# The front's bf16 transposes moved to DMA, and copies over bank pairs on ScalarE

**Profiler page.** The page is one execution under the profiler, slowest core; times in us unless marked ns, Lnnn a source line. Parts: engine busy times, 40 slices in busy tenths (PEclk is TensorE's granted clock), DMA queues, the critical chain, the costliest instruction groups (busy, mean ns, idle before and its releaser), DMA issues.

```text
span 1058.8 us, 22349 instructions
## 1 busy us (share of the span) xinstructions
PE 797.1 (75%) x7447; PEld 511.7 (48%) x7541; DVE 926.8 (88%) x1734; ACT 719.7 (68%) x798; POOL 658.9 (62%) x653
## 2 busy tenths in 40 slices
PE   6999999999975666666667667666667766667798
PEld 5878878787754233333333333333333333334797
DVE  4788889889876899999999999999999999997343
ACT  2462453345234599988988988999898998997120
POOL 4324223222311198988988988898898898898200
PEclk9999999999987589888988988988887798896899
DMA  8000000000000676767656655665665665656600
GB/s 264 26 5 7 11 11 0 10 10 0 1 1 20 171 109 121 118 113 119 124 107 117 123 112 112 124 116 108 117 121 107 120 120 109 120 109 114 76 40 40
DMA packets 303176, 88.69 MB, mean 84 GB/s; under 512 B 290566, under 2 KB 301084, under 8 KB 303132
## 3 DMA queue, kind: packets, MB, share of 16 engines
q1 hardware_dynamic: 302928, 88.12, 42.2%
q10 hardware_dynamic: 204, 0.02, 0.0%
HBM read 12.34 MB, written 2.10 MB: 14 GB/s over the span
## 4 chain that ended last, share of the span: by engine, by line
DVE 30%; issue 28%; PE 6%; DVEq 1%; DMA 0%; POOL 0%; SPq 0%; POOLq 0%; ACT 0%
DVE s_score L1686 17%; DVE s_score L1694 11%; PE ps L1374 2%; PE ps L1333 1%; PE ps L1637 1%; PE ps L1384 1%; PE ps L1660 1%; PE ps L1358 0%; DVE qT L1460 0%; DVE qT L1474 0%; DVEq L1684 0%; DMA qT<-x_all 0%; DVE s_stats L1464 0%; POOL s_rstd L1517 0%; DVE s_rz L1701 0%
## 5 line engine op out<-in xcount | busy, mean ns | idle before, releaser
L1733 ACT ACTIVATE s_prob<-s_score,s_bias,sq_tile 128x2048 uint8<-128x2048 f32 x256 | 536.0, 2094 | 61.2 <-POOL s_bias L1751 58.7
L1760 POOL TENSOR_SCALAR s_pT<-v1T 128x2048 bf16<-128x2048 uint8 x256 | 486.0, 1899 | 22.6 <-PE ps L1660 1.4
L1637 PE MATMUL ps<-kT,v1T 128*128 128x512 bf16 x938 | 340.3, 443 | 205.2 <-DVE s_score L1694 190.6
L1694 DVE TENSOR_SCALAR_CACHE_REDUCE s_score<-ps,s_smax 128x1024 f32<-128x1024 f32 x256 | 327.8, 1280 | 1.1 <-PE ps L1637 1.1
L1686 DVE TENSOR_SCALAR_CACHE_REDUCE s_score<-ps 128x1024 f32<-128x1024 f32 x256 | 312.3, 1220 | 4.1 <-PE ps L1637 3.9
L1637 PEld LDWEIGHTS ps<-kT,v1T 128*128 128x128 bf16 x1024 | 63.1, 100 | 350.5 <-DVE s_score L1694 344.9
L1660 PEld LDWEIGHTS ps<-w,s_pT 128*128 128x128 bf16 x4096 | 148.7, 100 | 83.7 <-issue 36.4
L1660 PE MATMUL ps<-w,s_pT 128*128 128x16 bf16 x4096 | 145.6, 172 | 3.5 <-POOL s_pT L1760 3.5
L1751 POOL TENSOR_SCALAR s_bias<-s_smax,sq_tile 128x1 f32<-128x1 f32 x256 | 67.7, 265 | 57.0 <-DVE s_score L1694 35.1
L1176 POOL TENSOR_SCALAR f_var_q<-f_mv 128x2 f32<-128x2 f32 x8 | 1.8, 222 | 121.5 <-DVE f_mv L862 121.5
L1733 ACT ACTIVATION_READ_ACCUMULATOR s_prob<-s_score,s_bias,sq_tile 128x1 f32 x256 | 47.8, 187 | 0.0
(11 more groups left out here) (177 smaller groups left out, 1153.2 us busy)
## 6 DMA issues: line engine op xcount, KB each, us to landing
v1T<-qT SPq DMA_DIRECT2D x32, 128.0 KB, 2.9
v1T<-s_prob SPq DMA_TRANSPOSE x256, 3.0
ctx<-in_ctx SPq DMA_DIRECT2D x8, 256.0 KB, 2.7
qT<-in_L_ffn_w SPq DMA_DIRECT2D x2, 1024.0 KB, 7.0
gu<-in_L_ffn_gate_up_proj SPq DMA_DIRECT2D x4, 512.0 KB, 6.3
qT<-x_all SPq DMA_DIRECT2D x16, 128.0 KB, 5.6
out<-qT SPq DMA_DIRECT2D x4, 512.0 KB, 2.6
x_all<-in_x SPq DMA_DIRECT2D x1, 1792.0 KB, 12.1
```

What stands on the lines that cost most here:

```text
L1637: last = pe.matmul(bank((SA[at.k % 2], SB)[half] + n), q_tile[:, at.slot(), at.head() // 2, at.head() % 2, :], keep["kT"][:, at.head() // ...
L1694: dve.tensor_scalar(score[:, n, HALF:ROWS], both(SB), 1.0, smax[:, n, 0:1], ALU.mult, ALU.max, accum_out=smax[:, n, 1:2]).then_inc(max_b, 1)
L1733: act.activation(prob[:, at.k % NP, :], score[:, n, :], ACT.Exp, bias=bias[:, n:n + 1], scale=sq_tile[:, at.slot(), 0, at.head():at.head() ...
L1760: pool.tensor_scalar(pT[:, v.k % NV, :, :].rearrange("p (w j) q -> p w j q", j=2), words[:, v.k % NW, :].bitcast(U8).rearrange("p (w q j) ...
```

**Starting point.**

| what | value |
|---|---|
| median of 3 runs | 1060.74 us |
| profiled execution, its time / its span | 1060.52 / 1058.8 us |
| one step of the front in the steady loop | about 37 us |
| 150 to 250 us: TensorE, VectorE, ScalarE, GpSimd busy | 95.1, 86.4, 41.3, 29.4 us of 100 |
| granted TensorE clock, 150 to 250 us / 300 to 320 us | 1.00 / 0.82 of full |
| bf16 transposes on TensorE per step (hidden, queries, keys, normed rows) | 1.2 + 1.1 + 1.1 + 0.4 us |
| VectorE per step: halves of key features, key-values, attended | 2 x 0.65, 4 x 0.30, 4 x 0.30 us |
| ScalarE per step: copies out of the transposes | 0.4 + 2 x 0.59 + 2 x 0.58 + 2 x 0.59 us |
| GpSimd per step: masked values | 2 x 1.09 us |

**Reference program.**

```python
k_prime = relu(einsum('bhnd,fd->bhnf', k, Wkf)) * mask
kv  = einsum('bhnf,bhne->bhfe', k_prime, v)
qkv = einsum('bhmf,bhfe->bhme', q_prime, kv)
x = x + (qkv / (q_prime . k_sum + 1e-8)) @ Wo.T + bo
h = gelu(bit_linear(rms_norm(layernorm(x)), w1))     # 1024 wide
x = x + bit_linear(h, w2)                            # both inputs rounded to 8 bit
q, k, v = fq(layernorm(x) @ Wq + bq), fq(ctx @ Wk + bk), fq(ctx @ Wv + bv)
attn = fq_unsigned(softmax(q k^T))                   # the part after the front
```

**Patch.** The SyncE queue issues DMA transposes for the normed rows (`zq`), the query and key blocks (`qn`, `k3`) and the hidden integers (`hq`); the transposes on TensorE and their copies on ScalarE are gone. `kp`, `kv` and `on` are now written by ScalarE alone, each over both banks of a pair; the masked values `v2` move from GpSimd to ScalarE. The query loads for the next part wait for all query and key transposes.

```diff
+            for l in range(G + 2):
+                a, b = l - 1, l - 2
+                if l + 1 < G:
+                    sp.wait_ge(ctx_turned, l + 1)
+                    sp.dma_start(ctx[:, :, :], ctx_rows[:, TPG * (l + 1):TPG * (l + 2), :]).then_inc(ctx_in, 16)
+                if 0 <= a < G:
+                    sp.wait_ge(zq_made, a + 1)
+                    if a:
+                        sp.wait_ge(h_mm, TPG * a)
+                    turned(zqT[:, :, :, :].rearrange("p i c q -> p (i c) q").bitcast(U16),
+                           zq[:, :, :].rearrange("p i d -> p (i d)"), z_turned)
+                if 0 <= b:
+                    sp.wait_ge(qn_made, b + 1)
+                    for i in range(TPG):
+                        turned(qT[:, :, TPG * b + i, :].bitcast(U16), qn[:, i].rearrange("p h q -> p (h q)"),
+                               q_turned[i])
+                if l < G:
+                    sp.wait_ge(k3_made, l + 1)
+                    for i in range(TPG):
+                        c = GR * l + P * i
+                        turned(keep["kT"][:, :, c:c + P].bitcast(U16), k3[:, i].rearrange("p h q -> p (h q)"),
+                               k3_turned[i])
+                if 0 <= a < G:
+                    for i in range(TPG):
+                        sp.wait_ge(hq_made, TPG * a + i + 1)
+                        if a:
+                            sp.wait_ge(w2_mm, TPG * (a - 1) + i + 1)
+                        turned(hqT[:, i, :, :].bitcast(U16), hq[:, i, :], h_turned[i])
 
             sp.wait_ge(made, MADE + PADDED + 1)
-            sp.wait_ge(q_evac, TPG)
+            for i in range(TPG):
+                sp.wait_ge(q_turned[i], 16 * G)
+                sp.wait_ge(k3_turned[i], 16 * G)
             sp.wait_ge(q_step, 4)
...
-            def hidden_turned(a, i):
-
-                due(pe, hq_made, TPG * a.n + i + 1)
-                for b in range(FC):
-                    last = pe.transpose(bank16(HIDDEN + i)[:, b * P:b * P + P], hq[:, i, b * P:b * P + P],
-                                        identb[:, :])
-                last.then_inc(h_turned, 1)
...
-                        due(pe, h_evac, TPG * a.n + i + 1)
+                        due(pe, h_turned[i], 16 * a.n + 16)
...
-                        act.activation(kp[:, i, 0:512], bank((PAIR0, PAIR1)[i]), ACT.Relu).then_inc(kp_evac_a, 1)
+                        due(act, v0_evac, TPG * l.n + i + 1)
+                        for n in range(2):
+                            act.mul(v2[:, i, :, n, :], v0[:, i, :, :].rearrange("p (j h) e -> p j (h e)", h=2),
+                                    own_mask[:, bass.ds(TPG * l.n + i, 1), n:n + 1].rearrange("p a b -> p (a b)")
+                                    ).then_inc(v2_made, 1)
+                        due(act, kp_mm, KC * (TPG * l.n + i) + KC)
+                        act.activation(kp[:, i, :], both((PAIR0, PAIR1)[i]), ACT.Relu).then_inc(kp_evac, 1)
...
-            def key_features(l, i):
-                due(dve, kp_mm, KC * (TPG * l.n + i) + 2)
-                dve.tensor_scalar(kp[:, i, 512:1024], bank((PAIR0, PAIR1)[i] + 1), 0.0, None, ALU.max
-                                  ).then_inc(kp_evac_d, 1)
```

More of the change, by code:

```diff
@@ L327, in front @@
         zq = sb("zq", [P, TPG, D], BF16)
-        zqT = sb("zqT", [P, KC, GR], BF16)
+        zqT = sb("zqT", [P, TPG, KC, P], BF16)
         zs = sb("zs", [P, 4, TPG])
@@ L356, in front @@
         y_turned, y_evac, q0_mm, q0_evac = map(sem, ("y_turned", "y_evac", "q0_mm", "q0_evac"))
-        vk_mm, v0_evac, k1_evac, v2_made = map(sem, ("vk_mm", "v0_evac", "k1_evac", "v2_made"))
-        kp_mm, kp_evac_a, kp_evac_d = map(sem, ("kp_mm", "kp_evac_a", "kp_evac_d"))
+        vk_mm, v0_evac, k1_evac = map(sem, ("vk_mm", "v0_evac", "k1_evac"))
+        kp_mm, kp_evac, v2_made = map(sem, ("kp_mm", "kp_evac", "v2_made"))
         qp_mm, qp_evac_a, qp_evac_d = map(sem, ("qp_mm", "qp_evac_a", "qp_evac_d"))
-        kv_mm, kv_evac_a, kv_evac_d = map(sem, ("kv_mm", "kv_evac_a", "kv_evac_d"))
@@ L361, in front @@
-        on_mm, on_evac_a, on_evac_d, den_step, o_made = map(
-            sem, ("on_mm", "on_evac_a", "on_evac_d", "den_step", "o_made"))
+        kv_mm, kv_evac = map(sem, ("kv_mm", "kv_evac"))
+        on_mm, on_evac, den_step, o_made = map(sem, ("on_mm", "on_evac", "den_step", "o_made"))
         o_turned, o_evac, wo_mm, x1_made, xbo_made = map(sem, ("o_turned", "o_evac", "wo_mm", "x1_made", "xbo_made"))
         ks_step, kdiv, kint, kq_made = map(sem, ("ks_step", "kdiv", "kint", "kq_made"))
-        k3_step, k3_made, k3_turned, k3_evac = map(sem, ("k3_step", "k3_made", "k3_turned", "k3_evac"))
+        k3_step, k3_made = map(sem, ("k3_step", "k3_made"))
@@ L368, in front @@
+        k3_turned = [sem(f"k3_turned{i}") for i in range(TPG)]
         f_stat, f_aggr, gain_step, gain_made, z_made, zg_made = map(
             sem, ("f_stat", "f_aggr", "gain_step", "gain_made", "z_made", "zg_made"))
-        zs_step, zr_made, zq_made, z_turned, z_evac = map(
-            sem, ("zs_step", "zr_made", "zq_made", "z_turned", "z_evac"))
+        zs_step, zr_made, zq_made, z_turned = map(sem, ("zs_step", "zr_made", "zq_made", "z_turned"))
         h_mm, gelu, hs_step, hr_made, hq_made = map(sem, ("h_mm", "gelu", "hs_step", "hr_made", "hq_made"))
-        h_turned, h_evac, w2_mm, x2_made = map(sem, ("h_turned", "h_evac", "w2_mm", "x2_made"))
+        h_turned = [sem(f"h_turned{i}") for i in range(TPG)]
@@ L375, in front @@
+        w2_mm, x2_made = map(sem, ("w2_mm", "x2_made"))
         q_stat, q_aggr, q_var, q_rstd, r_made, r_turned, r_evac, xbp_made = map(
             sem, ("q_stat", "q_aggr", "q_var", "q_rstd", "r_made", "r_turned", "r_evac", "xbp_made"))
-        q1_mm, q1_evac, q_step, qdiv, qn_made, q_turned, q_evac = map(
-            sem, ("q1_mm", "q1_evac", "q_step", "qdiv", "qn_made", "q_turned", "q_evac"))
+        q1_mm, q1_evac, q_step, qdiv, qn_made = map(sem, ("q1_mm", "q1_evac", "q_step", "qdiv", "qn_made"))
@@ L380, in front @@
+        q_turned = [sem(f"q_turned{i}") for i in range(TPG)]
         sums, total, mean, scale_made = sem("sums"), sem("total"), sem("mean"), sem("scale_made")
@@ L411, in follows, with two_banks @@
             return l.live and not (isinstance(l.n, int) and l.n + 1 == G)
+        def two_banks(i):
+            return both(i).rearrange("p (k r) -> p k r", k=2)[:, :, 0:16 * VH]
         def batch_rows(b):
@@ L434, in _, with turned @@
             sp.dma_start(keep["w1q"][:, :, :], wq1.rearrange("(c p) o -> p c o", p=P)).then_inc(late_in, 16)
-            with sp.Fori(1, G) as g:
-                sp.wait_ge(ctx_turned, g)
-                sp.dma_start(ctx[:, :, :], ctx_rows[:, bass.ds(TPG * g, TPG), :]).then_inc(ctx_in, 16)
+            def turned(dst, src, done):
+                sp.dma_start_transpose(dst, src.bitcast(U16)).then_inc(done, 16)
+            for l in range(G + 2):
[26 more added lines that the diff above has]
+                        turned(hqT[:, i, :, :].bitcast(U16), hq[:, i, :], h_turned[i])
             sp.wait_ge(made, MADE + PADDED + 1)
-            sp.wait_ge(q_evac, TPG)
+            for i in range(TPG):
+                sp.wait_ge(q_turned[i], 16 * G)
+                sp.wait_ge(k3_turned[i], 16 * G)
             sp.wait_ge(q_step, 4)
@@ L495, in context_turned @@
                 due(pe, ctx_in, 16 * n + 16)
-                due(pe, k3_evac, TPG * n - 1)
+                due(pe, q0_evac, KC * n)
                 turn32(bank(TURN), ctx, ctx_turned)
@@ L513, in key_values @@
             def key_values(l, i):
-                due(pe, v2_made, TPG * l.n + i + 1)
-                due(pe, kp_evac_a, TPG * l.n + i + 1)
-                due(pe, kp_evac_d, TPG * l.n + i + 1)
+                due(pe, v2_made, 2 * (TPG * l.n + i + 1))
+                due(pe, kp_evac, TPG * l.n + i + 1)
                 due(pe, qp_evac_a, 2 * l.n + i + 1)
@@ L530, in attend @@
                 due(pe, qp_evac_d, 2 * l.n + 2)
-                due(pe, kv_evac_a, 2 * (TPG * l.n + i + 1))
-                due(pe, kv_evac_d, 2 * (TPG * l.n + i + 1))
+                due(pe, kv_evac, 2 * (TPG * l.n + i + 1))
                 for j in range(PAIRS):
@@ L543, in hidden @@
                     for c in range(KC):
-                        last = pe.matmul(bank(HIDDEN + n), zqT[:, c, i * P:i * P + P],
+                        last = pe.matmul(bank(HIDDEN + n), zqT[:, i, c, :],
                                          keep["w1T"][:, c, 512 * n:512 * n + 512], start=(c == 0), stop=(c == KC - 1))
                 last.then_inc(h_mm, 1)
-            def hidden_turned(a, i):
-                due(pe, hq_made, TPG * a.n + i + 1)
-                for b in range(FC):
-                    last = pe.transpose(bank16(HIDDEN + i)[:, b * P:b * P + P], hq[:, i, b * P:b * P + P],
-                                        identb[:, :])
-                last.then_inc(h_turned, 1)
[L556 to L561, removed]
             def values_turned():
```

(104 more changed lines are left out.)

**Effect.** The kernel now needs 1.5% more time.

| | before | after |
|---|---|---|
| median of 4 runs each | 1061.6 us | 1077.9 us |
| ratio, 95% interval | | 1.015 (1.0121 to 1.0179) |
| span of the profiled execution | 1058.8 us | 1078.2 us |
| 150 to 250 us, TensorE / VectorE busy of 100 us | 95.1 / 86.4 | 86.4 / 69.7 |
| 150 to 250 us, granted TensorE clock | 1.00 | 0.90 |

What follows compares the result with a forecast made beforehand. TensorE (95% busy) and VectorE (83 to 90%) in turn set the front's pace, each step closing through the hidden integers; 1060.7 - 6 + 8 = 1063 us, with 3 us for a fallen clock 1066 us, range 1046 to 1086.

Steps and rivals of the forecast that it cites:

- The integers come about 2 us earlier: Front, each step: by the order of the steps, the last hidden integers come about 2 us earlier.
- ScalarE's new work delays the query features and eats part of the gain: Front, each step: ScalarE's fuller key features and masked values stand ahead of the query features; no size of its own.
- The DMA turn gives back 1.7 us or more a step: Close of each front step: hidden integers' DMA transpose, behind four others, replaces 1.3 us to second projection; 1.7 us or more lost.
- What is left is 0.8 us a step, some 6 us over the front: Front, the first 352 us: net gain left of about 0.8 us a step, some 6 us in all.
- 3 us in all for a fallen clock: Second projection after TensorE idles: a fallen clock may add 1 to 3 us a step; 3 us in all put in.
- The end: 6 us for query loads behind the last transposes, 1 to 2 us for the last group's turns: End of front: query loads wait for last query transposes, attention starts about 6 us later; last group's extra turns 1 to 2.

**Why the prediction was right, and where its sum was off.**

The main cause: with the hidden integers transposed by DMA, the second projection of every step waits for a transfer. With only that transpose put back on TensorE the kernel took 1046.8 us, against 1077.9 us with the whole change and 1061.6 to 1063.2 us before. Forecast were 1066 us, slightly slower, in 1046 to 1086; measured were 1077.9. The direction and its reason held, the size was three times the forecast one (16.3 us against about 5), and the range of 40 us was wide enough to hold it.

A step divides at the second projection into three parts. Means of four steps (from the second start of the projection to the sixth), in us:

| part of a step | before | whole change | whole change, hidden transposes issued first | whole change, hidden integers turned on TensorE |
|---|---|---|---|---|
| end of the projection to the last integers | 33.87 | 31.72 | 31.54 | 31.09 |
| last integers to the start of the next projection | 1.29 | 4.03 | 2.33 | 1.03 |
| the projection | 1.91 | 3.52 | 3.50 | 2.00 |
| step | 37.07 | 39.27 | 37.37 | 34.12 |

- *The integers come about 2 us earlier.* That held: 2.15 us in the mean (33.87 to 31.72). In one step, from the end of the second projection to the next last integers, it took 33.9 us before (191.30 to 225.17) and 32.2 us after (194.61 to 226.84): 1.6 us. With that transpose back on TensorE it was 31.1 us (211.34 to 242.43).
- *ScalarE's new work delays the query features and eats part of the gain.* With the ScalarE copies and masked values alone, and every transpose left on TensorE, the step became 1.0 us shorter (36.03 instead of 37.07), although 3.7 us were taken from VectorE, and the kernel took 1050.9 us. This half was no cause of the loss.
- *The DMA turn gives back 1.7 us or more a step, by an issue of 1.2 and a landing of 3.0 us.* This was sized too low: 2.7 us in the mean. In one step 3.75 us passed from the last integers to the start of the projection instead of 1.26 (226.84 to 230.59, against 225.17 to 226.43). The four query and key transposes ahead in the queue held the first hidden one there for 1.3 us. With the hidden ones issued first the step became 1.9 us shorter and the kernel took 1068.4 us.
- *What is left is 0.8 us a step, some 6 us over the front.* This doesn't follow from the two terms before it: 2 us less 1.7 or more leaves at most 0.3. With 0.3 us in 8 steps the forecast's own terms add up to 1060.7 - 2.4 + 8 + 3, about 1069 us.
- *3 us in all for a fallen clock.* This term failed, though the prediction had allowed 1 to 3 us a step. After 5.34 us without a matmul the projection took 3.57 us instead of 1.91, and the granted clock over it (230.5 to 234.1 us) was 0.50. All eight projections of the changed kernel took 3.37 to 3.57 us. That is 1.6 us a step in the mean in this row alone in the steady loop, where 3 us in all had put it at about 0.4, and 9.9 us over all eight (28.3 us together, against 18.3 before, where the last three took 2.68 to 3.27). The granted clock over 150 to 250 us was 0.90, and 1.00 both before and with the hidden transposes back on TensorE.
- *The end: 6 us for query loads behind the last transposes, 1 to 2 us for the last group's turns.* The first held: 9.5 us instead of 2.8 from the last query blocks to the next part, 6.7 us. The rest of the last two steps was sized too low. It added 5.4 us: from the start of the seventh projection to the last query blocks it took 50.3 us instead of 44.9. The lower clock is about 2 us of it: the seventh projection took 3.57 us instead of 2.84 (0.7 us), and the output product behind it 3.78 instead of 1.99 (1.3 us on the chain). The DMA turns of the last group cost 2.9 us, where 1 to 2 were forecast: 1.3 us for the hidden integers (2.2 us from the last integers to the projection instead of 0.9) and 1.6 us for the normed rows, whose reader was next here too. Their first reader started 2.9 us after they were made (327.10 to 329.99), before 1.3 us (318.88 to 320.20):

```profile
326.67 0.43 DVE L983 TENSOR_SCALAR f_zq<-f_z 128x512 bf16<-128x512 f32 x1
...
329.99 1.49 PE L576 MATMUL ps<-w,f_zqT 128*128 128x512 bf16 x3 [7.31 <-DMA f_zqT<-f_zq]
```

The whole sum as measured is then: 4.4 us gained ahead of the first projection, 10.5 us lost in six steps where 0.8 us a step was to be gained, and 12.1 us lost at the end where 7 to 8 were forecast. The 4.4 us belong to the transposes: the first projection started at 78.5 us before, at 79.3 with the ScalarE copies alone and at 73.0 with the hidden integers back on TensorE.

The clock rows show the fall: 0.50 over 190 to 195 us, where the projection runs, and a mean of 0.95 over the 34 us that follow. Mean granted clock (the column PEclk) in the windows of the kernel after, then in those of the kernel with the hidden transposes on TensorE:

```profile
190.00:195.00 5.00, 3.96 (x18) 2.90 (x19) 0.27 (x1) 0.00 (x0) 0.00 (x0) 0.50 0.49 108
195.00:229.00 34.00, 30.20 (x167) 25.05 (x166) 27.71 (x63) 15.97 (x28) 9.35 (x12) 0.95 0.20 39
...
```

```profile
200.00:250.00 50.00, 47.41 (x318) 40.57 (x318) 40.66 (x95) 26.40 (x47) 13.56 (x18) 1.00 0.25 50
```

The Trainium skill, page "TensorE: Matmul & The Clock Gate", section "Part 1: The HAM clock gate (the "warmup" mystery)", says that the engine's clock has two states, 1.2 and 2.4 GHz, and that a monitor of the array's recent activity chooses between them. By that rule, the trace agrees: 0.50 of full speed is the lower one, and over 200 to 250 us the kernel without the idle time stayed at the upper one.

What the page "DMA: Bandwidth & Descriptors" of the Trainium skill states in "Issuing engines are not separate DMA queues" was not tried here: DMAs issued from several engines still run on the same 16 DMA engines. No run here issued the hidden transposes from another engine. The kernel with them first in the queue shows what an emptier queue gives from SyncE, 1.9 us a step.

By the table, the 5.15 us a step that the DMA turn of the hidden integers cost are 3.0 us of longer wait, 1.5 us of slower projection and 0.6 us elsewhere in the step. With the hidden transposes issued first 3.25 us were left: 1.3 us of wait, 1.5 us of projection and 0.45 us elsewhere. What stays open is what lies in the last of these: part of it is the lower clock too, as the first context product took 2.46 us behind the projection (at 225.97 us, hidden transposes issued first) instead of 1.89 (at 245.01 us, hidden integers turned on TensorE). No run kept TensorE busy through the wait, so none shows what the same wait costs at the full clock. Nor was it separated which of the transposes of normed rows, queries and keys bring the 1.9 us a step between the kernel with the ScalarE copies alone (36.03 us) and the one with the hidden integers turned on TensorE (34.12 us).

**What to carry to other kernels.**

Move a transpose to DMA only where other work of the same step stands between it and its reader: the turns of normed rows, queries and keys together gained 1.9 us a step in the steady loop here, while the hidden integers, whose reader was next, lost 5.15 us. Where the other work runs out the gain goes too. With the hidden integers on TensorE and the other three kinds on DMA the seventh projection started 17.8 us earlier than with the ScalarE copies alone (278.23 against 295.98 us), but from there to the next part it took 57.6 us instead of 48.8, and the kernel gained only 4.1 us (1050.9 to 1046.8). Count four things for such a move: the landing time, the transfers ahead in the same queue, the clock of the matmuls after the wait, and whatever is issued behind the last transfer at a barrier. A busy share of 95% doesn't say that taking work away shortens the step; the chain that closes it does.

**What the runs showed of the hardware that was not expected.**

- An idle time of 3.9 to 7.05 us ahead of the same 16 matmuls went with 3.27 to 3.57 us for them, in each of the eight steps of the three kernels that turned the hidden integers by DMA; idle times of 0.16 to 0.75 us in the steady loops went with 1.91 us. One projection each of two kernels took longer without such an idle time: 2.68 us in the sixth step before, 2.28 us in the third with the hidden integers back on TensorE. The shorter wait of 3.9 us, with the hidden transposes first, didn't bring the clock back. Toward the end of the front the clock also fell after shorter gaps: with the ScalarE copies alone the seventh projection took 3.45 us after 0.90 us of idle time, at a granted clock of 0.52 (296.0 to 299.4 us).
- DMA transposes landed as fast in the front as in the attention (3.2 against 3.0 us), but the issue of four of them held SyncE for 5.5 us (221.63 to 227.09), longer than one takes to land.
- Taking the masked values off GpSimd moved a collision with VectorE and only in part removed it. The pair of instructions that makes `z` took 1.55 us before, beside the masked values, and 2.40 us after, beside GpSimd's two bias additions into x. Late in the front, with no GpSimd row beside it, it took 0.73 us in both kernels (at 277.50 and 285.42 us). The two GpSimd rows (starts at 243.09 and 244.32 us) cover nearly all of the VectorE row from 243.38 us:

```profile
243.09 1.27 POOL L1129 TENSOR_TENSOR x_all<-x_all,rows 128x512 f32 x1
243.38 2.40 DVE L824 TENSOR_SCALAR f_z<-x_all,f_mv,f_gain 128x256 f32 x2
...
244.32 1.32 POOL L1135 TENSOR_TENSOR x_all<-x_all,rows 128x512 f32 x1
```

Before, the bias additions fell beside later VectorE rows of the same normalization:

```profile
204.44 1.11 DVE L1040 TENSOR_SCALAR f_zs<-f_zs,wmean 128x2 f32<-128x2 f32 x1
205.47 1.28 POOL L1223 TENSOR_TENSOR x_all<-x_all,rows 128x512 f32 x1
205.58 1.59 DVE L1044 TENSOR_SCALAR f_z<-f_z,f_zs 128x256 f32<-128x256 f32 x2
```

These two VectorE rows took 0.21 and 0.62 us after (at 209.53 and 209.77 us). So the first pair lost 0.85 us and these gained 1.87 us. No run moved the bias additions alone.
